# Plain attention in a pipelined schedule: two transposed score pieces ahead of the fourth projection, output pieces moved to later steps

**Profile.** One profiled execution on the slowest core, in us unless ns is written; L12 is line 12 of the kernel. 1 busy time (PEld: TensorE's weight loads), 2 busy tenths in 40 slices (PEclk: granted clock), 3 DMA queues, 4 the chain that ended last, 5 costly groups with the idle time before them and its releaser, 6 DMA issues. The chain is left out here.

```text
span 837.9 us, 16869 instructions
## 1 busy us (share of the span) xinstructions
PE 693.5 (83%) x5072; PEld 565.4 (67%) x5073; DVE 507.8 (61%) x1383; ACT 369.5 (44%) x841; POOL 340.9 (41%) x492
## 2 busy tenths in 40 slices
PE   1888899998674999997189999999998626999991
PEld 1666666665374888886178887888785525888881
DVE  3767777787276555553676766676671383555554
ACT  5276666666531333332325554555454202333332
POOL 1565545647024566662002222222223025666640
PEclk9689999999875999999579999999999657999996
DMA  8500000000010111121300000000000201111115
GB/s 317 193 1 2 2 0 0 0 0 1 5 56 13 43 45 43 44 43 41 84 1 2 4 2 2 0 1 1 1 1 2 60 0 35 45 44 45 44 32 161
DMA packets 24192, 29.59 MB, mean 35 GB/s; under 512 B 4177, under 2 KB 20178, under 8 KB 23634
## 3 DMA queue, kind: packets, MB, share of 16 engines
q1 hardware_dynamic: 19026, 18.51, 6.8%
q0 software_dynamic: 5120, 10.50, 4.7%
HBM read 20.47 MB, written 8.39 MB: 34 GB/s over the span
## 5 line engine op out<-in xcount | busy, mean ns | idle before, releaser
L379 POOL TENSOR_SCALAR_AFFINE_SELECT cw_probs<-cw_probs 128x256 f32<-128x256 f32 x128 | 52.1, 409 | 154.6 <-ACT cw_probs L421 154.1
L1311 POOL DMA_INDIRECT y_dram<-m_ys,m_dst_row x80 | 78.7, 984 | 69.4 <-DVE m_ys L1261 69.4
L1222 ACT COPY m_hid_t<-m_ps 128x256 f32<-128x256 f32 x80 | 29.8, 372 | 156.3 <-PE m_ps L1181 156.3
L859 POOL DMA_INDIRECT m_xs<-xn_dram,m_src_row x80 | 77.5, 968 | 45.9 <-issue 20.7
L361 POOL TENSOR_TENSOR a_k_st<-a_k_all,consts 96x256 fp32r<-96x256 f32 x128 | 73.7, 610 | 44.9 <-DVE a_k_all L512 44.9
L524 DVE TENSOR_REDUCE a_row_max<-a_ps_s 128x2 f32<-128x512 f32 x128 | 83.6, 684 | 11.8 <-PE a_ps_s L631 11.6
L1189 PEld LDWEIGHTS m_ps<-down_w,m_hid_t 128*128 128x128 f32 x640 | 82.8, 191 | 11.0 <-issue 4.8
L425 ACT ACTIVATE a_probs<-a_ps_st 128x512 f32<-128x512 f32 x128 | 73.9, 598 | 32.2 <-PE a_ps_st L667 31.4
L1189 PE MATMUL m_ps<-down_w,m_hid_t 128*128 x640 | 85.2, 276 | 1.4 <-DVE m_hid_t L1253 1.3
L421 ACT ACTIVATE cw_probs<-c_ps_st 128x512 f32<-128x512 f32 (+1 forms) x128 | 62.6, 492 | 52.4 <-PE c_ps_st L582 49.3
L1253 DVE COPY m_hid_t<-m_ps 128x256 f32<-128x256 f32 x80 | 34.0, 425 | 57.1 <-PE m_ps L1181 57.1
(11 more groups left out here) (235 smaller groups left out, 1841.4 us busy)
## 6 DMA issues: line engine op xcount, KB each, us to landing
m_y<-y_dram SPq DMA_DIRECT2D x16, 256.0 KB, 4.9
gate_lo<-in_gate_w SPq DMA_DIRECT2D x1, 2048.0 KB, 9.2
up_lo<-in_up_w SPq DMA_DIRECT2D x1, 2048.0 KB, 14.3
down_w<-in_down_w SPq DMA_DIRECT2D x1, 2048.0 KB, 18.8
xn_dram<-m_xn SPq DMA_DIRECT2D x8, 256.0 KB, 2.4
m_xs<-xn_dram,m_src_row POOLq DMA_INDIRECT x80, 2.5
y_dram<-m_ys,m_dst_row POOLq DMA_INDIRECT x80, 2.3
cw_probs<-in_c_wqT SPq DMA_DIRECT2D x1, 1024.0 KB
```

Of the source, the lines that this page charges most:

```text
L379: pool.affine_select(out=diag, in_=diag, compare_op=ALU.is_ge, fill=0.0, base=0, pattern=[[0, 2], [1, P]], channel_multiplier=-1).then_inc ...
L859: pool.indirect_dma_start(out=xs[t % RING][:, :], out_offset=None, in_=xn_dram[:, :], in_offset=bass.IndirectOffsetOnAxis(ap=src_row[:, t: ...
L1311: pool.indirect_dma_start(out=y_dram[:, :], out_offset=bass.IndirectOffsetOnAxis(ap=dst_row[:, t - 2:t - 1], axis=0), in_=ys[(t - 2) % RIN ...
```

**Old kernel.**

| what | value |
|---|---|
| median of 3 runs | 839.55 us (839.2 to 839.75) |
| profiled execution, its span | 839.7 us, 837.9 us |
| TensorE matmul busy, whole span | 693.5 us (83%) |
| 120 to 160 us: PE / DVE / ACT / POOL busy of 40 us | 37.81 / 30.41 / 26.45 / 18.88 us |
| mean granted TensorE clock, 120 to 160 us | 0.96 |
| same transposed score (L667) two steps in a row | at 122.12 and 146.17 us |
| mean of one division in `end` part 0: L557, then L559, both VectorE | 253 ns, 292 ns |
| TensorE ahead of `end` part 0 (L701) waiting for `a_v_st`, 20 to 270 us | 8.1 us in 6 waits |

**Computes.**

```
x = x + plain_attention(layernorm(x))     # 8 images of 256 tokens x 128, 16 heads of 8
x = x + expert_ffn(layernorm(x))          # 8 experts, 2 per token
x = x + causal_attention(layernorm(x))
x = x + expert_ffn(layernorm(x))

# plain attention
q, k, v = split(x @ qkv_weight.T + qkv_bias)
probs   = softmax(q @ k.T / sqrt(8))
out     = (probs @ v) @ out_weight.T + out_bias
```

**Change tried.** Only two entries of the slot table change. Heads 0 and 1 of `shifted` go from slots 28 and 31 of the step to 26 and 30; the fourth projection is at slot 30, after the middle's pieces there, and the first score piece at 31. `keep_rest` on ScalarE is at slot 26 as well, ahead of `shifted`. The pieces of `end` go from slots 27, 33, 38, 44, 49, 55 to 33, 38, 42, 47, 51, 55.

```diff
     scores=[31, 36, 39, 41, 44, 46, 49, 51, 55, 58, 61, 64, 67, 70, 73, 75],
-    shifted=[85, 88, 91, 94, 95, 98, 101, 106, ...
+    shifted=[83, 87, 91, 94, 95, 98, 101, 106, ...
     values=[100, 106, 110, 116, 120, 125, 133, 134],
-    end=[141, 147, 152, 158, 163, 169],
+    end=[147, 152, 156, 161, 165, 169],
```

More of the change, by code:

```diff
@@ L75 @@
     scores=[31, 36, 39, 41, 44, 46, 49, 51, 55, 58, 61, 64, 67, 70, 73, 75],
-    shifted=[85, 88, 91, 94, 95, 98, 101, 106, 107, 110, 113, 114, 117, 120, 125, 128],
+    shifted=[83, 87, 91, 94, 95, 98, 101, 106, 107, 110, 113, 114, 117, 120, 125, 128],
     values=[100, 106, 110, 116, 120, 125, 133, 134],
-    end=[141, 147, 152, 158, 163, 169],
+    end=[147, 152, 156, 161, 165, 169],
     split=[44, 61])
```

**Outcome.** Run time stayed within half a per cent, up by 0.41%.

| | kernel before | changed kernel |
|---|---|---|
| median | 841.13 us (9 runs, 839.2 to 842.2) | 844.37 us (9 runs, 842.66 to 845.91) |
| ratio to before | | 1.0041, 95% interval 1.0027 to 1.0055 |
| profiled execution, its span | 839.7 us, 837.9 us | 843.24 us, 841.5 us |
| PE matmul busy, whole span | 693.5 us (83%) | 691.2 us (82%) |
| mean granted TensorE clock | 0.895 | 0.895 |

The change makes the kernel slower by about 0.4%. The hole that it was to fill is gone, and another has opened. Here is one step in the timeline of TensorE in the changed kernel (start us, us, instruction, in brackets the idle time before it and what ended it). The line that answers to the earlier trace rows is L701: it now follows a score without any wait.

What follows compares the result with a forecast made beforehand. TensorE was taken to set the pace in the score part, with next to no idle time. Costs against shorter waits were put at +0.4 us for each of six steps: 839.55 + 2.4, about 842.0 us, range 831 to 850.

Steps and rivals of the forecast that it cites:

- the wait for v goes: TensorE's 1.36 us wait before the first output transposes goes, since these now come nine slots after v.
- a new wait for the division of about 1.8 us opens in its place: TensorE's second output piece waits about 1.8 us for VectorE's division, which ends at about 143.2.
- ScalarE and VectorE gain about 1.4 us a step on the fourth projection: ScalarE reaches it near 140.25, not 141.59; VectorE gains about 1.4 us a step, less 0.55 us for the division.
- the transposed score of head 4 then starts as before: On TensorE, behind the new wait, this score starts near 143.5, against 143.61 before.
- one output piece more behind the wait costs about 0.3 us: On TensorE, one more output piece than before stands behind the transposed score of head 4, about 0.3 us.
- the shorter waits that were to stand against the cost: Shorter waits for exps and maxima, set against the added TensorE costs; no separate size given.
- matmuls behind the new wait may run at the lower clock: TensorE's matmuls after the new wait may slow in the score part, where it has no slack; no separate size given.
- the way to the other side: If exps and maxima hold the score part, about 1.3 us a step stays, about 832 us; faster by over 0.2% had 0.37.

**Why the prediction held, and which of its steps missed.**

The forecast was 842.0 us, slower than before by a little, with 831 to 850 as the range; measured were 844.37 us and a ratio of 1.0041 (1.0027 to 1.0055). The direction was right, and so was the trade of one wait of TensorE for another. Of the terms that gave the size, three missed and a fourth is borne out only in part, so that the number came close is partly luck. It was also a weak forecast: slower had a chance of 0.44, faster one of 0.37.

**The main cause.** The changed kernel takes away TensorE's wait for v, 1.36 us in each of the six steps that have a head, a middle and output pieces, and puts one of 1.61 us in its place, in which the second output piece waits for VectorE's division. This wait is so long because ScalarE does the exps of two heads before it hands on the fourth projection; VectorE's part of the projection, the first maximum and the division follow one another behind that. The proof is a change of ScalarE's order alone. With two, one and no exps ahead of the fourth projection the wait is 1.61, 1.13 and 0.64 us, a step at the full clock 23.15 to 23.25, 22.63 to 22.73 and 22.33 to 22.58 us (22.98 to 22.99 in the kernel before), and the ratio to the kernel before 1.0041, 0.9960 (0.9946 to 0.9974) and 0.9920 (0.9903 to 0.9936). Neither half of the change shows a loss by itself: with the two transposed scores moved alone the ratio was 1.0013 (0.9995 to 1.0031), with the output pieces moved alone 0.9962 (0.9950 to 0.9975). With the output pieces where they stood before, TensorE's own wait for v delays the fourth projection, the exps are done by then (VectorE takes the projection 7.53 us after the shift with both scores moved and 7.52 us with neither), and VectorE divides while it waits for it. With the pieces late, every exp ahead of the projection lengthens the wait for the division.

**Step by step.**

- That the wait for v goes: right; no such wait is left in the changed kernel.
- That a new wait for the division of about 1.8 us opens in its place: right, 1.61 us, in all six steps. A new wait of 0.55 us ahead of the first score was not foreseen.
- That ScalarE and VectorE gain about 1.4 us a step on the fourth projection: wrong by a factor of three. The prediction took its "before" from a step that ran partly at the lower clock (24.03 us, mean clock 0.93). In a step of the kernel before at the full clock, counted from the start of the shift, VectorE takes the projection 94.42 - 86.90 = 7.52 us in; after the change 145.96 - 138.88 = 7.08. The lead is 0.44 us. The two rows of the kernel before on which this bullet and the next rest, one of VectorE and one of TensorE:

```profile
94.42 0.87 DVE L512 SCALAR_TENSOR_TENSOR a_q_st<-a_ps_p,a_bias,a_q_st 32x256 fp32r<-32x256 f32 x2 [1.09 <-ACT a_q_st L410]
```

```profile
95.57 0.50 PE L667 MATMUL a_ps_st<-a_q_st,a_k_st 128*128 128x256 f32 x2
```

- That the transposed score of head 4 then starts as before: wrong, for the same reason. At the full clock it starts 95.57 - 86.90 = 8.67 us into the step before and 148.18 - 138.88 = 9.30 after, so 0.6 us later.
- That one output piece more behind the wait costs about 0.3 us: not borne out. From that score to the next shift it is 14.32 us before and 13.95 after; the rest of the step is 0.4 us shorter, and the sum comes to 0.2 us a step where the forecast had 0.4. What shortens it was not singled out. Of the shorter waits that were to stand against the cost, those for exps came (3.0 us in 6 before, 1.8 in 2 after, from 40 to 225 us), those for maxima did not (1.5 and 1.9 us, in 8 each).
- That matmuls behind the new wait may run at the lower clock: seen, at 0.50 for some 7 us in one step, but it isn't shown that this makes the kernel slower than before. Two of the six steps fell after the change, at a cost of 1.4 and 2.6 us, and three before, at 1.0 to 1.2 us each. In the one profile of each kernel, the time from the first shift to the last grew from 165.30 to 169.30 us. Six steps longer by 0.2 us or a little more at the full clock give about 1.4 us of these 4.0, and the dearer falls in them about 0.6. The other 2.0 lie in the first interval, the step ahead of these six (26.65 against 24.69 us, mean clock 0.79 against 0.84), which has no output piece and no wait for the division; with the output pieces moved alone, which leaves the order in that interval as it was before, it took 25.53 us at a mean clock of 0.80, so a good part of such a difference arises there with no change of order at all. Nor is the mean granted clock over whole runs lower after the change (0.887 to 0.897 in 9 runs) than before it (0.884 to 0.898 in 30). The measured 0.41% is about 3.4 us; what makes up the part of it beyond the 1.4 us stays open.
- That a lead of about 1.3 us a step might be kept and the time fall to about 832 us, the way to the other side: it didn't come, as the lead was 0.44 us. The 1.3 us also left out the 0.55 us of the division that the same prediction puts behind the first maximum.

The prediction also weighed the two halves as one package. That they work against each other could be read from the table of slots and ScalarE's queue: the exps moved ahead of a projection on which, after the other half of the change, the division depended.

**What the clock can add.** With the second output piece two slots earlier the wait for the division grew from 1.61 to 2.09 us, all six steps fell below the full clock, and the ratio to the kernel before went from 1.0041 to 1.0180 (1.0150 to 1.0209). That is about 11.7 us, four times what six waits longer by 0.48 us account for. Not all of the rest is the clock's: at the same mean of 0.93 a step took 25.40 to 25.60 us there and 24.62 us in the changed kernel. With the division put ahead of the first maximum, a step at the full clock got shorter (23.07 us), but five of six steps fell, and the kernel took 846.95 us, ratio 1.0074 (1.0046 to 1.0101). The Trainium skill, page "TensorE: Matmul & The Clock Gate", section "A second HAM failure mode: psum-queue depth-cycling", tells of a kernel in which short idle times between groups of matmuls make the clock swing between its levels, and throughput is lost in the swings. The traces here show such swings, with a longest hole of 1 to 2 us in a step and 1.0 to 2.6 us more for a step that falls, in the kernel before and in the changed one.

**What to carry to other kernels.**

When work is moved into a hole of one engine, follow every engine's queue in the new order: what now stands ahead of the piece that the next wait depends on? Here one exp of 0.5 us on ScalarE, an engine that is busy for two thirds of a step, decided between 0.4% slower and 0.4% faster. And before two steps are compared, read the granted clock of each: a step at a mean of 0.93 was 1.0 to 1.4 us longer here with the same instructions, and a lead measured against it is partly the clock's.

**What the hardware showed beyond that.**

- The longest hole alone doesn't tell whether the clock falls. Of the six steps with output pieces, three fell with a hole of 1.36 us (the kernel before), two with 1.61 (the changed kernel), five with 1.46, six with 2.09, none or one with 1.13 (two kernels), one with 0.95 to 1.02, none with 0.64; this is one profile of each kernel.
- TensorE's matmul busy time grows when the clock falls: 22.07 of 24.03 us against 20.67 of 22.99 us for the same 177 records. Over the whole span it went down (693.5 to 691.2 us) while the kernel became slower. The Trainium skill, page "Perfetto Trace Analysis", section "Identifying the Most-Contended Engine", calls this share a poor measure of how close a kernel is to its peak; these rows agree, as the share went down while the kernel got slower.
